# First stage of a two-layer graph kernel: running states in PSUM, copied in pairs by ScalarE, with counts and side jobs spread over three units

## The chip, the cores and the metric

The kernel runs on one core of one Trainium2 chip. The metric is the device time in microseconds (us). Engine names: PE is TensorE, PEld its weight loads, DVE is VectorE, ACT is ScalarE, POOL is GpSimd, SP is SyncE.

## What is computed

Two message-passing layers over 6,250 nodes with 256 features and 200,000 edges sorted by destination:

```python
h = relu(layernorm(x))
e = relu((h[dst] - h[src]) @ theta_w.T + theta_b + h[src] @ phi_w.T + phi_b)
x = x + segment_max(e, dst)                       # 0 where a node has no edge
h = relu(layernorm(x))
aggr = segment_sum(edge_weight[:, None] * h[dst], src) + (1 + eps) * h
h = relu(relu(aggr @ W1 + b1) @ W2 + b2)
x = x + (h - mean(h)) * scale / sqrt(var(h) + 1e-10) + offset
```

## The kernel before

**First stage, the fold.** The edges stand in destination order, 1,563 to a partition; column k holds one edge per partition, 128 edges. POOL issues an indirect gather (L490) that brings the 128 transformed rows of a column from table_b into a slot of gring, a ring of 16 slots filled in batches of four. POOL issues batch n once the fold has used batch n - 4. DVE folds the column: one SCALAR_TENSOR_TENSOR (L1195) takes the state of column k - 1, adds keep0 (0 within a run of one destination, hugely negative at its start) and takes the maximum with the gathered row. The new state stands in sring, an SBUF ring of 16 slots, and SP stores it to HBM in batches of four (store_states). 49 of the columns (RAW) take a row of a_sb in place of a gathered one.

**Beside the fold, a sort.** The second layer needs the edges in source order, so a sorting network runs on the same core in the same stage. It has 193 units; unit u lies between the folds of columns 8 + 8u to 15 + 8u (LEAD is 8, PIECES is 8). After the fold of a unit's column 2, 3 and 4 DVE compares keys (L1141, L1146, L1150), after columns 5 and 6 it exchanges values (COPY_PREDICATED, L1156 and L1160); for that ACT first copies half of the keys into PSUM (partner, L597) and all of the values (valbuf, L601), the latter once keys_sorted and vals_sorted of the unit before have come. 22 of the units are turns: PE transposes keys and values (L842), ACT copies them out (L609), and DVE has nothing but folds.

**Beside both, side jobs.** For i from 0 to 48 the units 3i, 3i + 1 and 3i + 2 (parts 0, 1 and 2 of triple i) carry a block of side work. It makes a_sb's row block from two products, an even job 2i and an odd job 2i + 1: ACT normalises (L640, L549), PE turns (L749), ACT copies (copy_job, L616), PE multiplies (product_job: L754, and for the odd job two bias products L825 and L826), ACT evacuates (evac_job, L620). It also counts edges per node: PE finds four pieces of 512 columns (find_piece, L799; the last is 28 wide) and ACT reduces each with a Sign (count_piece, L579, with a read of the accumulator behind it). Before the change all four pieces lie in part 2, in two banks, found0 and found1.

Each engine runs its own program in order; semaphores join them. `folded[0]` counts the folds, `stored[0][r]` the stores.

Of the kernel before, what the change touches and what calls it, by code (L numbers as in the profile page):

```python
# [81 lines left out]
def two_gnn_layers(nc, x, src, dst, edge_weight, theta_w, theta_b, phi_w, phi_b,  # L82
# [62 lines left out]
    with ctx:  # L145
# [97 lines left out]

        spread_ps = found0
# [28 lines left out]

        keys_built, keys_flipped, partner_copied = sem("keys_built"), sem("keys_flipped"), sem("partner_copied")
# [83 lines left out]
        def _(sp):  # L358
# [183 lines left out]
        def _(act):  # L542
# [29 lines left out]
            def count_piece(l, t, m):  # L572
# [4 lines left out]
                bank = found1 if l else found[q % 2]  # L577
# [34 lines left out]
            def copy_job(q):  # L612
# [3 lines left out]
                act.activation(hst[:, 1, :], side_tp[:, 0:D], ACT.Copy).then_inc(s_copied, 1)  # L616
# [7 lines left out]
            for u, unit in enumerate(UNITS):  # L624
                if unit.kind == "turn":
                    sort_turn(unit)
                else:
                    sort_stage(unit)
                i, part = divmod(u, 3)
                if i < NB and part == 0:  # L630
                    act.wait_ge(raw_stat, 2 * i + 2)
# [13 lines left out]
                if i < NB and part == 2:  # L645
                    copy_job(2 * i)
# [89 lines left out]
        def _(pe):  # L736
# [51 lines left out]
            def find_piece(l, t, m):  # L788
# [3 lines left out]
                if l and q:  # L792
                    pe.wait_ge(counted[l], q)
                elif q >= 2:
# [603 lines left out]
```

## Time and profile before

| | |
|---|---|
| time, median of 3 runs | 4099.59 us (4099.13 to 4101.94) |
| time of the profiled execution | 4111.23 us |
| its span, first to last instruction | 4109.4 us |
| busy: POOL, DVE | 3062.7 us (75%), 3129.6 us (76%) |
| busy: PE, ACT | 2384.1 us (58%), 1665.1 us (41%) |
| gathers of the first stage | 85 to 2022 us |
| gathers of the second layer | 2122 to 4005 us |

Busy time is that of instructions alone. The profiled execution is 11.6 us longer than the median of the timed runs; about 0.2% (8 us) is what a measurement of this kernel can tell from no change.

### The profile page before, as it was taken

The numbers are of one execution on the slowest core, as the hardware profiler recorded it, in microseconds if no ns is written. First come the engines' busy times: TensorE is split into PE (matmuls) and PEld (weight loads), VectorE is DVE, ScalarE is ACT, GpSimd is POOL, SyncE is SP. The second block draws the span as 40 slices with busy tenths as digits, with TensorE's granted clock in tenths as the row PEclk, the third lists the DMA queues.
The fourth block names the chain that finished last, engine by engine and source line by source line (L and its number), as shares of the span: only waits on it lengthen the run. The fifth ranks groups of instructions, "written<-read, shape, count | busy, mean of one in ns | idle before, by whom it ended". The sixth has DMA issues, their size and how long they took to land.

```text
span 4109.4 us, 36359 instructions
## 1 busy us (share of the span) xinstructions
PE 2384.1 (58%) x9009; PEld 1725.9 (42%) x9009; DVE 3129.6 (76%) x6002; ACT 1665.1 (41%) x3657; POOL 3062.7 (75%) x3192
## 2 busy tenths in 40 slices
PE   5334444444444441000078888889888888777786
PEld 5112222222222220000056666667666666655565
DVE  6998888888888887777676666667666667676687
ACT  4344344444444443222164444444444444333335
POOL 6777777777777777777667777777777777777775
PEclk8556565666655655555589999999999999999998
DMA  8666666666666666666656666666666666666664
GB/s 256 204 211 208 206 214 209 211 209 209 212 211 210 209 212 211 205 204 206 196 185 212 213 217 213 217 213 212 213 217 213 216 213 213 213 217 213 216 208 142
DMA packets 302416, 862.20 MB, mean 210 GB/s; under 512 B 65238, under 2 KB 100221, under 8 KB 302205
## 3 DMA queue, kind: packets, MB, share of 16 engines
q0 software_dynamic: 152448, 417.04, 35.0%
q1 hardware_dynamic: 145981, 439.54, 29.3%
q10 hardware_dynamic: 3776, 3.31, 0.2%
q8 instruction: 72, 1.18, 0.1%
q14 instruction: 139, 1.14, 0.1%
HBM read 428.68 MB, written 430.94 MB: 209 GB/s over the span
## 4 chain that ended last, share of the span: by engine, by line
POOL 47%; issue 27%; DVE 12%; DMA 9%; PE 3%; ACT 1%; SPq 0%; DVEq 0%; POOLq 0%; ACTq 0%
POOL gring L534 30%; POOL gring L490 17%; DMA gring<-table_b,src_i 6%; DVE sring L1195 5%; DVE valbuf L1156 2%; DMA gring<-table_hw,keybuf 1%; DVE valbuf L1160 1%; PE partner L754 1%; DVE swap L1141 1%; POOL gring L515 1%; DMA table_b<-rows_n 1%; DVE bn L962 0%; PE found L799 0%; DMA gring<-states,last_i 0%; PE side_tp L904 0%
## 5 line engine op out<-in xcount | busy, mean ns | idle before, releaser
L490 POOL DMA_INDIRECT gring<-table_b,src_i x1514 | 1476.4, 975 | 465.6 <-issue 425.2
L534 POOL DMA_INDIRECT gring<-table_hw,keybuf x1503 | 1425.8, 949 | 477.3 <-issue 449.9
L1195 DVE SCALAR_TENSOR_TENSOR sring<-sring,keep,gring 128x256 f32<-128x256 f32 x1514 | 725.3, 479 | 308.7 <-DMA gring<-table_b,src_i 284.3
L904 PE MATMUL side_tp<-a_sb,src_i 128*128 128x256 f32 x2940 | 789.8, 392 | 201.9 <-DVE src_i L1322 200.9
L904 PE MATMUL partner<-a_sb,src_i 128*128 128x256 f32 x2940 | 763.1, 382 | 0.0
L904 PEld LDWEIGHTS side_tp<-a_sb,src_i 128*128 128x128 f32 x2940 | 548.3, 193 | 405.4 <-DVE src_i L1322 319.8
L1293 DVE SCALAR_TENSOR_TENSOR sring<-sring,valbuf,swap 128x256 f32<-128x256 f32 x781 | 375.5, 481 | 306.9 <-issue 225.3
L904 PEld LDWEIGHTS partner<-a_sb,src_i 128*128 128x128 f32 x2940 | 564.9, 192 | 78.8
L1322 DVE TENSOR_SCALAR src_i<-found,node_half 128x512 f32<-128x512 f32 x735 | 515.0, 744 | 0.2 <-PE partner L904 0.2
L705 ACT ACTIVATE swap<-gring,valbuf 128x256 f32<-128x256 f32 x721 | 300.8, 463 | 498.8 <-DMA gring<-table_hw,keybuf 497.0
L799 PE MATMUL found<-listf,pick 128*128 128x512 f32 (+1 forms) x784 | 389.1, 605 | 94.0 <-DVE pick L1031 75.2
L705 ACT ACTIVATE partner<-gring,valbuf 128x256 f32<-128x256 f32 x392 | 171.5, 470 | 564.6 <-DMA gring<-table_hw,keybuf 564.6
L601 ACT ACTIVATE valbuf<-valbuf 128x1664 f32<-128x1664 f32 x171 | 271.7, 1589 | 313.8 <-DVE valbuf L1160 313.7
L1293 DVE SCALAR_TENSOR_TENSOR sring<-sring,valbuf,partner 128x256 f32<-128x256 f32 x392 | 188.4, 481 | 254.0 <-issue 237.2
L597 ACT ACTIVATE partner<-keybuf 128x832 f32<-128x832 f32 (+3 forms) x173 | 148.6, 860 | 513.6 <-DVE keybuf L1150 430.8
L579 ACT ACTIVATE found<-found,node_half 128x512 f32<-128x512 f32 (+1 forms) x392 | 214.4, 547 | 213.7 <-PE found L799 209.8
L754 PE MATMUL side_mm<-wb_t,hst 128*128 128x256 f32 x196 | 96.9, 647 | 340.1 <-ACT hst L616 340.1
L842 PE MATMUL partner<-ident,keybuf 128*128 128x128 f32 x286 | 66.3, 407 | 369.4 <-DVE keybuf L1150 367.6
L799 PEld LDWEIGHTS found<-listf,pick 128*128 128x128 f32 x784 | 160.4, 227 | 262.8 <-ACT found L579 118.3
L1156 DVE COPY_PREDICATED valbuf<-swap,valbuf 128x832 f32<-128x832 int32 (+3 forms) x173 | 226.3, 1310 | 0.0
L1160 DVE COPY_PREDICATED valbuf<-swap,valbuf 128x832 f32<-128x832 int32 (+3 forms) x173 | 225.6, 1305 | 0.0
L754 PE MATMUL side_mm<-wa_t,hst 128*128 128x256 f32 x196 | 93.7, 628 | 223.0 <-ACT hst L616 223.0
(185 smaller groups left out, 2925.8 us busy)
## 6 DMA issues: line engine op xcount, KB each, us to landing
states<-sring SPq DMA_DIRECT2D x780, 512.0 KB, 3.0
gring<-table_b,src_i POOLq DMA_INDIRECT x1514, 2.9
gring<-table_hw,keybuf POOLq DMA_INDIRECT x1503, 3.1
table_b<-rows_n SPq DMA_DIRECT2D x24, 256.0 KB, 4.5
table_hw<-a_sb SPq DMA_DIRECT2D x24, 256.0 KB, 2.4
out_x<-sring SPq DMA_DIRECT2D x24, 256.0 KB, 2.7
x_sb<-in_x SPq DMA_DIRECT2D x6, 896.0 KB, 14.2
gring<-states,last_i POOLq DMA_INDIRECT x98, 3.1
```

The source lines that it names most:

```text
L490: pool.indirect_dma_start(gring[:, SLOT_OF[k], :], None, table_b, bass.IndirectOffsetOnAxis(ap=src_i[:, k:k + 1], axis=0)).then_inc(gather ...
L534: pool.indirect_dma_start(gring[:, k % SPAN, :], None, table_hw, bass.IndirectOffsetOnAxis(ap=idx1[:, k:k + 1], axis=0)).then_inc(gathered ...
L601: act.activation(moved[:, :], vals[:, :], ACT.Copy).then_inc(vals_copied, 1)
L705: last = act.activation(weighted_row(n, s), row, ACT.Copy, scale=weight[:, k:k + 1])
L754: last = pe.matmul(bank_ap, rows_turned[:, k * P:(k + 1) * P], weights[:, k, :], start=(k == 0), stop=(k == KH - 1 and not more))
L799: pe.matmul(bank[:, 0:w], pick[:, t % 2, :], listf[:, lo:lo + w], start=True, stop=True)\
L904: last = pe.matmul(picked_row(s), onehot[(NB * r + t) % 3][:, s * P:(s + 1) * P], a_sb[:, t, :], start=(t == 0 and s % 2 == 0), stop=(t == ...
L1156: last = dve.copy_predicated(m_hi, scratch(swap_i, at, width, length), v_lo)
L1160: last = dve.copy_predicated(m_lo, scratch(swap_i, at, width, length), v_hi)
L1195: dve.scalar_tensor_tensor(sring[:, k % SPAN, :], sring[:, (k - 1) % SPAN, :], keep0[:, k:k + 1], row, ALU.add, ALU.max).then_inc(folded[0 ...
L1293: dve.scalar_tensor_tensor(sring[:, k % SPAN, :], sring[:, (k - 1) % SPAN, :], keep1[:, k:k + 1], weighted_row(n, s), ALU.mult, ALU.add)\
L1322: dve.tensor_scalar(onehot[q % 3], spread_ps[:, 0:512], node_half[:, t:t + 1], None, ALU.is_equal)\
```

## The change

The running state of the first stage no longer lives in SBUF. It cycles through four places in two PSUM banks, found0 and side_tp (`state(k)`, two columns to a bank). ACT copies two finished states at a time, 128x512, from a bank to sring (`states_upto`). It may copy the pair of columns k and k + 1 once column k + 2 is folded, and the fold of an even column k + 4 waits for that copy (`states_copied`). The wait for a free place in sring moves from DVE to ACT; the stores of SP wait for `states_copied`. `states_upto(c)` copies all pairs that end at column c - 1 or before, and stands ahead of ACT's other work at many places, in one program order.

Since found0 and side_tp are taken, the counting pieces use found1 alone, one at a time, and the turned rows of the side jobs move to the second half of side_mm. A turn now also waits for the evacuation of the job before. The counts of triple i - 1 move from part 2 to parts 0 and 1 of triple i, two pieces in each.

```diff
+        state_ps = [found0, side_tp]
+        side_turn = side_mm[:, D:2 * D]
+        def state(k):
+            return state_ps[k // 2 % 2][:, k % 2 * D:(k % 2 + 1) * D]
...
-                sp.wait_ge(folded[l], BATCHES[n][-1] + 1)
+                if l == 0:
+                    sp.wait_ge(states_copied, BATCHES[n][-1] // 2 + 1)
+                else:
+                    sp.wait_ge(folded[l], BATCHES[n][-1] + 1)
...
+            def states_upto(c):
+                while 2 * pairs_done[0] + 2 <= c and 2 * pairs_done[0] < CP:
+                    k = 2 * pairs_done[0]
+                    n, some = OWNER[k], min(2, CP - k)
+                    act.wait_ge(folded[0], min(k + 3, CP))
+                    if k == BATCHES[n][0] and n >= SLOTS:
+                        act.wait_ge(stored[0][n % SLOTS], states_stored(n - SLOTS))
+                    act.activation(flat(sring[:, k % SPAN:k % SPAN + some, :]), state_ps[k // 2 % 2][:, 0:some * D], ACT.Copy)\
+                        .then_inc(states_copied, 1)
+                    pairs_done[0] += 1
-            def sort_stage(unit):
+            def sort_stage(unit, base):
+                states_upto(base if unit.flips else base - 4)
...
                 last.then_inc(partner_copied, 1)
+                states_upto(base - 2)
                 if n:
                     act.wait_ge(vals_sorted, n)
                 act.activation(moved[:, :], vals[:, :], ACT.Copy).then_inc(vals_copied, 1)
-            def sort_turn(unit):
+            def sort_turn(unit, base):
                 for m in range(8):
+                    states_upto(base - 4 + m)
...
+                if 0 < i <= NB and part == 0:
+                    states_upto(base)
+                    evac_job(2 * (i - 1), a_sb[:, i - 1, :])
...
                 if 0 < i <= NB and part == 0:
-                    evac_job(2 * (i - 1), a_sb[:, i - 1, :])
+                    states_upto(base + 3)
                     copy_job(2 * i - 1)
+                    states_upto(base + 5)
+                    count_piece(0, i - 1, 0)
+                    states_upto(base + 7)
+                    count_piece(0, i - 1, 1)
...
-                if 0 < i <= NB and part == 2:
-                    act.wait_ge(folded[0], LEAD + PIECES * (3 * i + 1) + 3)
+                if 0 < i <= NB and part == 1:
+                    states_upto(base + 2)
+                    count_piece(0, i - 1, 2)
+                    states_upto(base + 4)
+                    count_piece(0, i - 1, 3)
+                    states_upto(base + 5)
+                    act.wait_ge(folded[0], base + 3)
                     evac_job(2 * i - 1, a_sb[:, i - 1, :])
                 if i < NB and part == 2:
+                    states_upto(base)
                     copy_job(2 * i)
+                    states_upto(base + 2)
                     act.wait_ge(s_turned, 2 * i + 1)
                     normal(hst[:, 0, :], i).then_inc(s_norm, 1)
-                    for m in range(4):
-                        count_piece(0, i, m)
+            states_upto(CP + 2)
...
+                if 0 < i <= NB and part == 0:
+                    turn_job(2 * i - 1)
+                    find_piece(0, i - 1, 0)
+                    product_job(2 * i - 1, i - 1)
+                    find_piece(0, i - 1, 1)
+                if 0 < i <= NB and part == 1:
+                    find_piece(0, i - 1, 2)
+                    find_piece(0, i - 1, 3)
...
-                n = OWNER[k]
-                if k == BATCHES[n][0] and n >= SLOTS:
-                    dve.wait_ge(stored[0][n % SLOTS], states_stored(n - SLOTS))
+                if k % 2 == 0 and k >= 4:
+                    dve.wait_ge(states_copied, k // 2 - 1)
...
-                dve.scalar_tensor_tensor(sring[:, k % SPAN, :], sring[:, (k - 1) % SPAN, :],
-                                         keep0[:, k:k + 1], row, ALU.add, ALU.max).then_inc(folded[0], 1)
+                dve.scalar_tensor_tensor(state(k), state(k + 3), keep0[:, k:k + 1], row, ALU.add, ALU.max)\
+                    .then_inc(folded[0], 1)
```

(`state(k + 3)` is the place of column k - 1, since the four places repeat.) The spread of the last state, the shift of the counts and the place of count_up and last_edges follow the same moves.

ACT's program, from the normalisation in part 2 of one triple to part 0 of the next. L579 are the counts, L597 and L601 the copies of keys and values for the sort, L632 the root, L620 and L616 the evacuation and the copy. Before:

```order
L549 ACTIVATE hst<-x_sb,ln 128x256
L579 ACTIVATE found0,signs<-found0,node_half 128x512
L579 ACTIVATE found1,signs<-found1,node_half 128x512
L579 ACTIVATE found0,signs<-found0,node_half 128x512
L579 ACTIVATE found1,signs<-found1,node_half 128x27
L582 ACTIVATE after_row<-found1 128x1
L597 ACTIVATE partner<-keybuf0 128x832
L601 ACTIVATE valbuf1<-valbuf0 128x1664
L632 ACTIVATE raw_std<-raw_mv,ln_eps 128x1
L620 ACTIVATE a_sb<-side_mm 128x256
L616 ACTIVATE hst<-side_tp 128x256
```

The same part 0, up to the first rows of part 1, after the change. L606 are the copies of state pairs, L590 the counts, L623 and L628 the copies for the sort, L648 and L644 the evacuation and the copy, L665 the root:

```order
L606 ACTIVATE sring<-side_tp 128x512
L648 ACTIVATE a_sb<-side_mm 128x256
L665 ACTIVATE raw_std<-raw_mv,ln_eps 128x1
L606 ACTIVATE sring<-found0 128x512
L644 ACTIVATE hst<-side_mm 128x256
L606 ACTIVATE sring<-side_tp 128x512
L590 ACTIVATE found1,signs<-found1,node_half 128x512
L606 ACTIVATE sring<-found0 128x512
L590 ACTIVATE found1,signs<-found1,node_half 128x512
L623 ACTIVATE partner<-keybuf1 128x784
L628 ACTIVATE valbuf1<-valbuf0 128x1664
L606 ACTIVATE sring<-side_tp 128x512
```

Two counts now stand between part 0's copies and the key copy of the next unit, and the pair copy that frees the fold of column 2 of a unit stands right behind the value copy.

PE's program for one triple before, from the even product of part 2 (wb_t) over the turn of the odd job and the counting pieces (L799) to the odd product (wa_t):

```order
L754 MATMUL side_mm<-wb_t,hst 128x256 x2
L749 MATMUL side_tp<-ident,hst 128x128 x2
L799 MATMUL found0<-listf,pick 128x512
L799 MATMUL found1<-listf,pick 128x512
L799 MATMUL found0<-listf,pick 128x512
L799 MATMUL found1<-listf,pick 128x28
L754 MATMUL side_mm<-wa_t,hst 128x256 x2
L825 MATMUL side_mm<-bias_a,ones 128x256
L826 MATMUL side_mm<-bias_a,ones 128x256
```

And after the change (L841 are the counting pieces, L793 the turns, L798 the products):

```order
L798 MATMUL side_mm<-wb_t,hst 128x256 x2
L793 MATMUL side_mm<-ident,hst 128x128 x2
L841 MATMUL found1<-listf,pick 128x512
L798 MATMUL side_mm<-wa_t,hst 128x256 x2
L865 MATMUL side_mm<-bias_a,ones 128x256
L866 MATMUL side_mm<-bias_a,ones 128x256
L841 MATMUL found1<-listf,pick 128x512 x2
L841 MATMUL found1<-listf,pick 128x28
```

The first counting piece now stands between the odd job's turn and its product, and the second behind that product.

## Rows read from the trace of the kernel before

**Rows 1.** Costliest groups of the page: count, busy us and mean ns, idle before, releaser

```profile
L490 POOL DMA_INDIRECT gring<-table_b,src_i x1514 | 1476.4, 975 | 465.6 <-issue 425.2
L534 POOL DMA_INDIRECT gring<-table_hw,keybuf x1503 | 1425.8, 949 | 477.3 <-issue 449.9
L1195 DVE SCALAR_TENSOR_TENSOR sring<-sring,keep,gring 128x256 f32<-128x256 f32 x1514 | 725.3, 479 | 308.7 <-DMA gring<-table_b,src_i 284.3
...
L1293 DVE SCALAR_TENSOR_TENSOR sring<-sring,valbuf,swap 128x256 f32<-128x256 f32 x781 | 375.5, 481 | 306.9 <-issue 225.3
...
L1156 DVE COPY_PREDICATED valbuf<-swap,valbuf 128x832 f32<-128x832 int32 (+3 forms) x173 | 226.3, 1310 | 0.0
```

**Rows 2.** Gathers of line 490: ns min/median/max; idle before them (us, times)

```profile
L490 POOL DMA_INDIRECT gring<-table_b,src_i x1514: 942/949/2018, 85.0 to 2021.6; - x190
...
  DVE sring L1195: 36.0, 118
```

**Rows 3.** Timeline of POOL, 1006 to 1013 us: start, duration

```profile
1007.39 1.18 POOL L490 DMA_INDIRECT gring<-table_b,src_i  x1 [0.30 <-issue]
```

**Rows 4.** Timeline of DVE in the same stretch

```profile
1007.27 0.48 DVE L1195 SCALAR_TENSOR_TENSOR sring<-sring,keep,gring 128x256 f32<-128x256 f32 x1
```

**Rows 5.** Two stretches, fold instructions alone: us, DVE busy (count)

```profile
150.00:1600.00 1450.00, 566.75 (x1184) 0.61 0.64 210
1600.00:2021.00 421.00, 158.08 (x330) 0.52 0.62 205
```

**Rows 6.** 400 to 1600 us by line and shape: count, busy us, mean ns

```profile
L1195 DVE SCALAR_TENSOR_TENSOR sring<-sring,keep,gring 128x256 f32<-128x256 f32 x942 | 451.3, 479 | 184.7 <-DMA gring<-table_b,src_i 171.2 <-DVE sring L1195 0.5 <-issue 0.2
L601 ACT ACTIVATE valbuf<-valbuf 128x1664 f32<-128x1664 f32 x106 | 168.6, 1590 | 160.4 <-DVE valbuf L1160 160.3
...
L597 ACT ACTIVATE partner<-keybuf 128x832 f32<-128x832 f32 x62 | 55.1, 890 | 152.5 <-DVE keybuf L1150 152.5
...
L609 ACT ACTIVATE keybuf<-partner 128x512 f32<-128x512 f32 x51 | 30.2, 599 | 78.8 <-PE partner L842 78.8
L620 ACT ACTIVATE a_sb<-side_mm 128x256 f32<-128x256 f32 x80 | 29.8, 373 | 0.0
```

**Rows 7.** Folds of line 1195: ns min/median/max, first and last start, form

```profile
L1195 DVE SCALAR_TENSOR_TENSOR sring<-sring,keep,gring x1514: 445/479/552, 92.7 to 2026.4; 128x256 f32<-128x256 f32 x190
```

**Rows 8.** Timeline of PE, 960 to 993 us

```profile
964.50 2.08 PE L754 MATMUL side_mm<-wa_t,hst 128*128 128x256 f32 x4 [6.55 <-ACT hst L616]
...
967.52 1.06 PE L826 MATMUL side_mm<-bias_a,ones 1*128 1x256 f32 x2
...
984.04 0.63 PE L749 MATMUL side_tp<-ident,hst 128*128 128x128 f32 x2
```

**Rows 9.** Timeline of PE, 984.3 to 985.9 us: first counting piece

```profile
984.47 1.74 PE L799 MATMUL found<-listf,pick 128*128 128x512 f32 x2
```

**Rows 10.** Timeline of PE, 986.25 to 986.9 us: second counting piece

```profile
986.03 1.02 PE L799 MATMUL found<-listf,pick 128*128 128x512 f32 x2
```

**Rows 11.** Timeline of PE, 760 to 763.2 us: shortest odd product

```profile
760.72 1.13 PE L754 MATMUL side_mm<-wa_t,hst 128*128 128x256 f32 x4 [1.42 <-ACT hst L616]
...
762.32 0.59 PE L826 MATMUL side_mm<-bias_a,ones 1*128 1x256 f32 x2
```

**Rows 12.** Timeline of DVE, 1040 to 1110 us: a unit's columns 2 and 6

```profile
1090.00 0.48 DVE L1195 SCALAR_TENSOR_TENSOR sring<-sring,keep,a_sb 128x256 f32<-128x256 f32 x1
...
1095.83 1.02 DVE L1160 COPY_PREDICATED valbuf<-swap,valbuf 128x832 f32<-128x832 int32 x1
```

**Rows 13.** Timeline of ACT, 982 to 993 us: one counting piece

```profile
986.24 0.66 ACT L579 ACTIVATE found<-found,node_half 128x512 f32<-128x512 f32 x1 [3.63 <-PE found L799]
986.82 0.19 ACT L579 ACTIVATION_READ_ACCUMULATOR found<-found,node_half 128x1 f32 x1
```

**Rows 14.** Stretches of PE: us, busy (count), granted clock PEclk, DMA share, GB/s

```profile
964.00:968.00 4.00, 3.50 (x8) 0.50 0.91 306
```

More of the change, by code:

```diff
@@ L576, in count_piece @@
                 w = PIECE if m < 3 else LAST_PIECE
-                bank = found1 if l else found[q % 2]
+                bank = found1
                 piece = bank[:, 0:w]
@@ L615, in copy_job @@
                     act.wait_ge(s_product, q)
-                act.activation(hst[:, 1, :], side_tp[:, 0:D], ACT.Copy).then_inc(s_copied, 1)
+                act.activation(hst[:, 1, :], side_turn, ACT.Copy).then_inc(s_copied, 1)
             def evac_job(q, target):
@@ L624, in _ @@
             for u, unit in enumerate(UNITS):
+                base = LEAD + PIECES * u
                 if unit.kind == "turn":
-                    sort_turn(unit)
+                    sort_turn(unit, base)
                 else:
-                    sort_stage(unit)
+                    sort_stage(unit, base)
                 i, part = divmod(u, 3)
+                if 0 < i <= NB and part == 0:
+                    states_upto(base)
+                    evac_job(2 * (i - 1), a_sb[:, i - 1, :])
                 if i < NB and part == 0:
+                    states_upto(base + 1)
                     act.wait_ge(raw_stat, 2 * i + 2)
@@ L791, in find_piece @@
                     pe.wait_ge(picked[l], t + 1)
-                if l and q:
+                if q:
                     pe.wait_ge(counted[l], q)
-                elif q >= 2:
-                    pe.wait_ge(counted[l], q - 1)
                 lo = 1 + m * PIECE
                 w = PIECE if m < 3 else LAST_PIECE + 1
-                bank = found1 if l else found[q % 2]
+                bank = found1
                 pe.matmul(bank[:, 0:w], pick[:, t % 2, :], listf[:, lo:lo + w], start=True, stop=True)\
@@ L804, in shift_counts @@
                 pe.wait_ge(cum_made[l], 1)
-                pe.matmul(found[0][:, 0:NB], below[:, :], cum[:, 1:NB + 1], start=True, stop=False)
-                pe.matmul(found[0][:, 0:NB], wrap[:, :], cum[:, 0:NB], start=False, stop=True).then_inc(cum_shifted[l], 1)
+                pe.matmul(found1[:, 0:NB], below[:, :], cum[:, 1:NB + 1], start=True, stop=False)
+                pe.matmul(found1[:, 0:NB], wrap[:, :], cum[:, 0:NB], start=False, stop=True).then_inc(cum_shifted[l], 1)
             def turn_job(q):
                 pe.wait_ge(s_norm, q + 1)
-                if q:
-                    pe.wait_ge(s_copied, q)
-                turn(side_tp, hst[:, 0, :]).then_inc(s_turned, 1)
-            def product_job(q, i):
-                pe.wait_ge(s_copied, q + 1)
                 if q == 0:
@@ L820, in product_job @@
                     pe.wait_ge(s_evac, q)
+                turn(side_turn, hst[:, 0, :]).then_inc(s_turned, 1)
+            def product_job(q, i):
+                pe.wait_ge(s_copied, q + 1)
                 if q % 2 == 0:
@@ L849, in _ @@
                     product_job(2 * i, i)
-                    turn_job(2 * i + 1)
-                if 0 < i <= NB and part == 0:
-                    product_job(2 * i - 1, i - 1)
-                if i < NB and part == 2:
-                    for m in range(4):
-                        find_piece(0, i, m)
-                if u == 3 * NB + 3:
+                if u == 3 * NB + 4:
                     shift_counts(0)
             def spread_carry(l):
-                pe.wait_ge(folded[l], CP)
+                if l == 0:
+                    pe.wait_ge(states_copied, -(-CP // 2))
+                else:
+                    pe.wait_ge(folded[l], CP)
                 turn(tp[0], tail_row).then_inc(tail_turned[l], 1)
@@ L1044, in last_edges @@
                 dve.wait_ge(cum_shifted[l], 1)
-                dve.tensor_tensor(has[:, l, :], cum[:, 1:NB + 1], found[0][:, 0:NB], ALU.is_gt)
+                dve.tensor_tensor(has[:, l, :], cum[:, 1:NB + 1], found1[:, 0:NB], ALU.is_gt)
                 chain(dve.tensor_scalar(last_f[:, :], cum[:, 1:NB + 1], -1.0 - spare, None, ALU.add))
@@ L1071, in _ @@
             chain(dve.tensor_scalar(keep0[:, :], keep0[:, :], -1.0, BIG, ALU.add, ALU.mult))
-            chain(dve.memset(sring[:, SPAN - 1, :], 0.0))
+            chain(dve.memset(state(3), 0.0))
             def prepare0(k):
@@ L1212, in _ @@
                         pick_of(0, t)
-                    if u == 3 * NB + 1 and piece == 7:
+                    if u == 3 * NB + 3 and piece == 7:
                         count_up(0)
-                    if u == 3 * NB + 4 and piece == 7:
+                    if u == 3 * NB + 6 and piece == 7:
                         last_edges(0, P * CP)
```

3 lines of the change are left out of this document (added).

## The prediction

> **What bounds the kernel now.** I read the costliest groups first. POOL's gathers of the first stage, 1,514 at 975 ns, and those of the second layer, 1,503 at 949 ns, cover nearly the whole span, with an idle time before each of some 0.3 us that waits for nothing visible (425.2 and 449.9 us in all) [rows 1]. So a gather costs 0.975 + 0.30 = 1.28 us in the first stage and 1.25 us in the second layer. Of the waits of the first-stage gathers only 36.0 us in 118 cases end with a fold, 0.3 us each, the same gap as elsewhere: the fold never holds POOL up [rows 2]. DVE's folds in turn wait 171.2 us for gathers between 400 and 1600 us [rows 6]. POOL paces the stage; DVE has 171.2 / 1200 = 14% in hand.
>
> Why is a gather 26 ns dearer in the first stage? The median is 949 in both; a tail makes the mean, up to 2018 ns [rows 2]. The gather at 1007.39 took 1.18 us [rows 3], and it began while a fold ran, 1007.27 to 1007.75 [rows 4]. That fold reads two SBUF tensors, its state and the row; the second layer's folds read one of the two from PSUM and its gathers keep 949.
>
> The pace that the stage has to beat: 1,184 folds in 1,450 us from 150 to 1600 us [rows 5], that is 29.39 us for the 24 columns of a triple. 48 triples run with the full side work; the remaining columns behind 1600 us, 330 of them with a gathered row, have none.
>
> **The change, part by part.**
>
> *Shorter gathers.* The fold now reads its state from PSUM, as in the second layer, so gathers should take 949 ns. That is worth 26 ns x 1,514 = 39 us if POOL keeps the pace everywhere, to a triple (23 gathers) 0.6 us: 28.8 in place of 29.4. Behind 1600 us I do count it: 330 x 26 ns = -8.6 us.
>
> *The fold itself.* No row shows a fold with the state both read from and written to PSUM. Nearest: the second layer's fold reads one input from PSUM at 481 ns against 479 [rows 1]. At the far end stands the longest fold of the stage, 552 ns, 73 more than the median [rows 7]. I take 10 ns more, near the 2 that the row gives, since PSUM is now on both sides; a fold shorter than today's is not excluded (445 at the least), but would save no more than DVE's share below. The Trainium skill, "VectorE: DVE Perf Modes", section "The TRN2 errata", speaks against the change: it gives a fixed part of 120 cycles for an operand from PSUM and 58 from SBUF. By that page the fold would be some 65 ns longer, an estimate from its figures at 0.96 GHz, while the row of the second layer shows 2 ns; the sum with it would stand near 4160 where mine stands at 4133.
>
> *ACT's new chain.* 12 pair copies a triple, 128x512 out of PSUM, which L609's copy prices at 599 ns: 7.2 us on an engine with room. What matters is their place. ACT's order now ties it to the fold, and the fold of column 2 of each unit needs the pair that ACT copies behind the value copy of 1.59 us. I follow the loop of a plain triple from V, the moment when the values of part 2 are sorted (prices from rows 6 unless another group is named, times after V):
>
> - value copy to 1.63, pair copy to 2.23, evacuation (372 ns) to 2.60;
> - PE's turn starts at 2.65 (it now waits for that evacuation), and turn and first counting piece take 984.04 to 986.21 on PE, 2.17 [rows 8, 9]: 4.82. The copy of the turned rows lies beside it;
> - the odd product with its bias runs 4.08 us (964.50 to 968.58) [rows 8]: to 8.8;
> - the second counting piece, now behind that product: 1.02 us with matmuls at the higher level [rows 10], 1.74 at the lower [rows 9]: to 9.75 or 10.5. ACT stands before its second count all this time, and behind that count stand, in order, the key copy, the value copy and the pair copy that column 2 of part 1 needs;
> - count 0.66 + 0.19 less the overlap, 0.8 [rows 13]; key copy 0.8 (0.89 less overlap), value copy 1.5, pair copy 0.6, start of the fold 0.05: together 3.75.
>
> Column 2 of part 1 is folded from 13.5 (or 14.2) on. DVE alone would be there at about 11: column 2 of part 0 starts at 2.3, its comparing columns take 6.85 us, the last three folds and the small work 1.9. It waits 2.5 us.
>
> From there DVE leads: from column 2 to sorted values a unit takes 6.85 us (1090.00 to 1096.85) [rows 12] when an exchange takes 1.02 us; with the mean exchange of 1310 ns [rows 1] twice, 7.43. Then value copy, pair copy and start again, 2.25, and part 2's 7.43. So the loop is 13.5 + 7.43 + 2.25 + 7.43 = 30.6 us, 0.1 more for ten folds of 10 ns.
>
> *Which clock level.* The odd product before runs at a granted clock of 0.50, the lower one (1.2 GHz) [rows 14], after PE stood idle 6.55 us [rows 8]. At its shortest it took 760.72 to 762.91, 2.19 us, so nearly all at 2.4 GHz [rows 11]. In the new order 2.2 us of turn and counting run right ahead of it; before, the counting pieces went over to the higher level between 984.47 and 986.03, after even product and turn [rows 8 to 10]. Some products will be shorter in part, so for the 13.5 I take 13.2, nearer the row of 4.08 than that of 2.19. With all of it fast the second count still stands behind the pair copy that waits for column 6 (folded 2.3 + 5.5 after V, copied by 8.4), and the start of column 2 is 8.4 + 0.1 + 3.75 = 12.3.
>
> *Turns.* 15 of the 48 triples have a turn in part 1 or 2. There the eight bare folds are gated by ACT's transposed copies (599 ns each, six and two short ones, between the pair copies). By the same counting a turn in part 1 saves about 1 us, in part 2 next to nothing: 0.15 off the mean loop.
>
> Loop: 13.2 + 17.1 + 0.1 - 0.15 = 30.25 us against 29.39. 0.86 x 48 = +41 us, in which gathers are no longer the limit, so their 0.6 us is lost.
>
> *Plain units behind 1600 us:* value copy, pair copy and start, 2.25, and 7.43: 9.7 us against eight gathers, 8 x 1.25 = 10.0. POOL keeps the pace; the cover is only 0.3 us.
>
> *The end.* The last store and the last state's turn now stand behind one more ACT copy: +0.6 us. The stores' wait is otherwise off the path: a place in sring is needed 16 columns, 20 us, later. Setting up PSUM states costs nothing: one memset for another.
>
> **Sum.** +41 - 8.6 + 0.6 = +33 us. 4111.2 + 33 = 4144 in a profiled execution; less the 11.6 us between profile and median, **4133 us**, between 4108 and 4165 for this case.
>
> **Rivals.**
>
> 1. *POOL keeps the pace.* If the loop comes under 28.8 us, all gathers' 39 us come back: 4060. For it: DVE's 14% in hand, a ring of 16 rows that takes up short waits. Against it: even the fast case is 29.4 by my counting; I would have to be 0.6 us off. Chance 0.16.
> 2. *The fast chain.* Product and counting piece at the higher level: 12.3 in place of 13.2 gives a loop of 29.35, no change for 48 triples, and -8 at the end: about 4090. Between 4070 and 4108. For it the counting pieces, the second of which ran fast behind other work [rows 10]; against it the odd product of 4.08 us [rows 8], in which PE was busy throughout and gained nothing. Chance 0.20.
> 3. *The slow chain.* Product 4.08 and second piece 1.74: 14.2, loop 31.25, +89 us: 4181. 0.11.
> 4. *A dearer fold in PSUM.* At the far end of its bounds, 73 ns more [rows 7] on each of the ten folds of the loop is 0.73 us, 35 us over 48 triples: 4133 + 30 = about 4163. For it: no row has both sides in PSUM. Against it: the 2 ns of the row that has one. Chance 0.08. The page named above would have its time by the same mechanism, near 4160.
>
> **Chances.** My case 0.45, nearly all of it slower by over 0.2%. Faster: 0.16 and over half of rival 2: 0.28. Same: 0.11. Slower: 0.61. The range that leaves out a tenth at each side: 4064 to 4182; my case alone 4108 to 4165.
>
> **What would show it.** Gathers of the first stage with a mean near 949 ns in either case: if not, the tail has another cause than the fold's two SBUF inputs. Fold rows near 490 ns. The chain of waits of DVE's fold: below 1600 us mostly on ACT's pair copy, no longer on gathers, with the longest waits, 2 to 3 us, at column 2 of part 1. POOL then waits visibly for the fold. Folds from 150 to 1600 us: about 1,150 in place of 1,184. Odd products near 4 us, the second counting piece right behind. Behind 1600 us the pace of a gather falls to 1.25. The second layer unchanged. I am wrong if DVE's waits on ACT stay under 1 us a triple (rival 1), if products run at 2.4 GHz (rival 2), or if the folds are much longer than 490 ns (rival 4).

## The result and the profile after

The changed kernel takes 4083.61 us (median of 5 runs, 4080.56 to 4083.73) against 4099.59 (4098.37 to 4101.94) before: a ratio of 0.9959, 95% interval 0.9948 to 0.9971. It is 0.41% faster, some 16 us. The forecast was 4133 us, slower, with 4064 to 4182 as its range: the range holds, the sign is wrong.

The profiled execution after has a span of 4078.8 us. These are its costliest groups of the first stage (columns as in [rows 1]; L501 are the first stage's gathers, L545 the second layer's, L606 the pair copies, L1239 the folds):

```profile
L501 POOL DMA_INDIRECT gring<-table_b,src_i x1514 | 1436.4, 949 | 479.5 <-issue 417.0
L545 POOL DMA_INDIRECT gring<-table_hw,keybuf x1503 | 1421.7, 946 | 477.1 <-issue 450.2
...
L606 ACT ACTIVATE sring<-found 128x512 f32<-128x512 f32 x391 | 233.8, 598 | 308.3 <-DVE side_tp L1239 301.9
...
L1239 DVE SCALAR_TENSOR_TENSOR found<-found,keep,gring 128x256 f32<-128x256 f32 x391 | 190.5, 487 | 84.5 <-DMA gring<-table_b,src_i 77.9
```

The gathers of the first stage fell from 975 ns [rows 1] to 949, the value of the second layer. The group of folds shown takes 487 ns with the state in PSUM on both sides, 8 more than before; the mean of all 1,563 is 490.

Who the folds waited for, over the whole stage, from the view of line 1239, with three of the five forms of the fold (ns min/median/max):

```profile
L1239 DVE SCALAR_TENSOR_TENSOR found<-found,keep,gring x391: 470/491/495, 93.5 to 1998.5; 128x256 f32<-128x256 f32 x196
L1239 DVE SCALAR_TENSOR_TENSOR side_tp<-side_tp,keep,gring x390: 467/485/540, 96.9 to 1997.3; 128x256 f32<-128x256 f32 x195
L1239 DVE SCALAR_TENSOR_TENSOR side_tp<-found,keep,gring x342: 469/492/541, 95.8 to 1999.1; 128x256 f32<-128x256 f32 x171
...
  ACT sring L606: 154.8, 161
  DMA gring<-table_b,src_i: 103.2, 108
```

Before, the folds' idle time ended with gathers and, but for 1.2 us, with nothing else, 284.3 us [rows 1]. Now 154.8 us end with a pair copy and 103.2 with a gather. The fold now has two masters, and POOL's view shows how much of that reaches it:

```profile
L501 POOL DMA_INDIRECT gring<-table_b,src_i x1514: 940/946/2022, 84.6 to 1994.9; - x190
...
  DVE found L1239: 34.4, 92
  DVE side_tp L1239: 23.4, 56
```

57.8 us in 148 cases, of which 0.3 us each are the gap that every gather has; in [rows 2] it was 36.0 in 118. So of 155 us of waits for ScalarE only some 13 us, 57.8 less 148 x 0.305, stop a gather.

Where those 13 us lie is seen from GpSimd's waits in two stretches (total us, times, longest). From 130 to 400 us:

```profile
POOL gring L501 <- DVE found L1239: 9.7, 11, 3.4
POOL gring L501 <- DVE side_tp L1239: 8.7, 8, 3.0
```

And from 400 to 1600 us:

```profile
POOL gring L501 <- DVE found L1239: 21.0, 69, 0.3
POOL gring L501 <- DVE side_tp L1239: 14.0, 46, 0.3
```

Behind 400 us no wait for the fold is longer than the usual 0.3 us. All of the 13 us lie ahead of it, in the first eight of the 48 triples (138 to 385 us), which have no turn among them: the first turn is unit 28.

The pace, as in [rows 5]:

```profile
150.00:1600.00 1450.00, 585.97 (x1197) 0.59 0.65 213
```

1,197 folds in 1,450 us, 29.07 us for 24 columns, where the forecast had about 1,150. The second profile of the kernel before (below) has 1,186, 29.34.

### The profile page after: what moved, and what is told of

It is laid out like the page before. It is cut to its first block, busy times and chain, and to the rows that moved or that the text cites. A ratio compares the mean times of both kernels' runs of the same rounds, so it can differ in the third digit from the quotient of the medians.

```text
span 4078.8 us, 37710 instructions
## 1 busy us (share of the span) xinstructions
PE 2400.7 (59%) x9009; PEld 1712.3 (42%) x9009; DVE 3134.7 (77%) x6002; ACT 2081.5 (51%) x4439; POOL 3018.1 (74%) x3192
## 4 chain that ended last, share of the span: by engine, by line
POOL 38%; issue 29%; DVE 12%; ACT 9%; PE 7%; DMA 5%; DVEq 0%; SPq 0%; ACTq 0%; POOLq 0%
POOL gring L545 29%; POOL gring L501 8%; ACT valbuf L628 3%; DVE found L1239 3%; DVE side_tp L1239 3%; ACT sring L606 2%; DVE valbuf L1205 2%; PE found L841 2%; DMA gring<-table_b,src_i 2%; DVE swap L1186 2%; DMA gring<-table_hw,keybuf 1%; PE side_mm L798 1%; POOL gring L526 1%; PE partner L798 1%; ACT partner L623 1%
## 5 line engine op out<-in xcount | busy, mean ns | idle before, releaser
L501 POOL DMA_INDIRECT gring<-table_b,src_i x1514 | 1436.4, 949 | 479.5 <-issue 417.0
L545 POOL DMA_INDIRECT gring<-table_hw,keybuf x1503 | 1421.7, 946 | 477.1 <-issue 450.2
L949 PE MATMUL partner<-a_sb,src_i 128*128 128x256 f32 x2940 | 763.2, 382 | 0.0
L841 PE MATMUL found<-listf,pick 128*128 128x512 f32 (+1 forms) x784 | 451.4, 664 | 274.0 <-ACT found L590 198.0
L606 ACT ACTIVATE sring<-found 128x512 f32<-128x512 f32 x391 | 233.8, 598 | 308.3 <-DVE side_tp L1239 301.9
L606 ACT ACTIVATE sring<-side_tp 128x512 f32<-128x512 f32 x391 | 232.0, 593 | 306.1 <-DVE found L1239 305.4
L841 PEld LDWEIGHTS found<-listf,pick 128*128 128x128 f32 x784 | 158.3, 234 | 446.6 <-ACT found L590 331.1
L793 PE MATMUL side_mm<-ident,hst 128*128 128x128 f32 x196 | 63.1, 424 | 417.2 <-ACT a_sb L648 400.1
L628 ACT ACTIVATE valbuf<-valbuf 128x1664 f32<-128x1664 f32 x171 | 271.4, 1587 | 50.4 <-DVE valbuf L1205 50.1
L1239 DVE SCALAR_TENSOR_TENSOR found<-found,keep,gring 128x256 f32<-128x256 f32 x391 | 190.5, 487 | 84.5 <-DMA gring<-table_b,src_i 77.9
L590 ACT ACTIVATE found<-found,node_half 128x512 f32<-128x512 f32 (+1 forms) x392 | 214.6, 548 | 55.3 <-PE found L841 55.1
```

The lines of the kernel that those rows point to most:

```text
L501: pool.indirect_dma_start(gring[:, SLOT_OF[k], :], None, table_b, bass.IndirectOffsetOnAxis(ap=src_i[:, k:k + 1], axis=0)).then_inc(gather ...
L545: pool.indirect_dma_start(gring[:, k % SPAN, :], None, table_hw, bass.IndirectOffsetOnAxis(ap=idx1[:, k:k + 1], axis=0)).then_inc(gathered ...
L606: act.activation(flat(sring[:, k % SPAN:k % SPAN + some, :]), state_ps[k // 2 % 2][:, 0:some * D], ACT.Copy)\
L841: pe.matmul(bank[:, 0:w], pick[:, t % 2, :], listf[:, lo:lo + w], start=True, stop=True)\
L949: last = pe.matmul(picked_row(s), onehot[(NB * r + t) % 3][:, s * P:(s + 1) * P], a_sb[:, t, :], start=(t == 0 and s % 2 == 0), stop=(t == ...
L1239: dve.scalar_tensor_tensor(state(k), state(k + 3), keep0[:, k:k + 1], row, ALU.add, ALU.max)\
```

## The experiments

The times in this section stand beside runs of the kernel before on the same chip (4096.8, 4100.4 and 4101.6 us in the three batches), so the ratios are what to compare. A "plain" triple below is one that has no turn in its three units nor in the unit just before; of the 48 triples 23 are plain, 25 touch a turn. Their lengths are worked out from the starts of the folds of columns 8 + 24i and 32 + 24i in each trace.

**The kernel before, profiled again.** No edit.

> The kernel before, profiled once more, unchanged. The first profiled execution took 4111.23 us where the timed runs had a median of 4099.59. If those 11.6 us were that one execution's own, this profile comes out at 4098 to 4103 us; if a profile of this kernel always costs them, near 4111.

4097.45 us, just below the range, and a span of 4095.6: the 11.6 us were that one execution's own. What differs in it is the first stage. Its gathers (columns as in [rows 1]), and its folds from 150 to 1600 us (as in [rows 5]):

```profile
L490 POOL DMA_INDIRECT gring<-table_b,src_i x1514 | 1466.8, 969 | 465.5 <-issue 425.0
```

And the folds:

```profile
150.00:1600.00 1450.00, 569.42 (x1186) 0.61 0.65 211
```

Gathers 969 ns, not 975, and 1,186 folds from 150 to 1600 us, not 1,184. This profile is the fairer base: its last fold starts at 2016.0 us, that of the changed kernel at 1999.1. The difference of 16.9 us is the whole of the 16 us measured.

**e1: no pair copies.**

```diff
-                    act.wait_ge(folded[0], min(k + 3, CP))
+                    if k < SPAN:
+                        act.wait_ge(folded[0], k + 3)
...
-                    act.activation(flat(sring[...]), state_ps[...], ACT.Copy).then_inc(states_copied, 1)
+                    if k < SPAN or k + 2 >= CP:
+                        act.activation(flat(sring[...]), state_ps[...], ACT.Copy).then_inc(states_copied, 1)
...
-                if k % 2 == 0 and k >= 4:
+                if k % 2 == 0 and 4 <= k <= SPAN + 2:
                     dve.wait_ge(states_copied, k // 2 - 1)
```

(The stores wait for the folds in place of the copies.)

> The changed kernel with ScalarE's pair copies left out except the first eight and the last one, so that the fold waits for no copy and the stored states are stale ones (the output is not the reference's). Counts and side jobs stay where the change put them. Theory A, that the pair copies' order on ScalarE takes back part of what the shorter gathers give: gathers stay at 949 ns, GpSimd sets the pace everywhere at 1.25 us a gather, 48 triples at 28.8 us each in place of 29.0, in all 4070 to 4076 us. Rival B, that the copies are hidden and something else (the spread counts, the side jobs' longer waits) holds the 48 triples at 29.0 us: 4081 to 4086 us, no change against the changed kernel.

4067.19 us, 0.9927 (0.9914 to 0.9941), 3 us below theory A's range. Against the changed kernel's 0.9959 the pair copies cost 0.32%, some 13 us. Rival B falls. Who waited for whom, 400 to 1600 us (total us, times, longest):

```profile
DVE found L1246 <- DMA gring<-table_b,src_i: 90.4, 66, 3.9
DVE side_tp L1246 <- DMA gring<-table_b,src_i: 70.0, 48, 4.0
```

The folds wait for gathers alone again, 160 us, as before the change. Plain triples take 29.29 us and the others 28.23, in the mean 28.74: the pace of the gathers, 23 x 1.25 = 28.8.

**e2: the same program with the state in SBUF.**

```diff
         def state(k):
-            return state_ps[k // 2 % 2][:, k % 2 * D:(k % 2 + 1) * D]
+            return rows_n[:, k % 4, :]
```

(with the pair copy reading the same places, and the first memset behind the stores that used them.)

> The changed kernel with its four places for the running state in SBUF (in rows_n, free in this stage) and all else the same: pair copies, waits, counts. The fold reads two SBUF tensors again. Theory A, that a gather that begins while such a fold runs is held up by it: gathers of the first stage back to a mean of about 975 ns, 26 ns x 1514 = 39 us more than the changed kernel where GpSimd is the bound, so 4110 to 4125 us, slower than the kernel before by what the copies cost. Rival C, that the gathers became shorter because the fold moved in time against them (its waits for ScalarE): gathers stay near 949 ns and the time at 4082 to 4088 us.

4108.46 us, 1.0031 (1.0022 to 1.0040). Theory A holds, just below its range. Its gathers:

```profile
L501 POOL DMA_INDIRECT gring<-table_b,src_i x1514 | 1469.8, 971 | 472.9 <-issue 425.9
```

And its folds, with what ended their idle time (us, times):

```profile
L1241 DVE SCALAR_TENSOR_TENSOR rows_n<-rows_n,keep,gring x1514: 438/481/554, 93.3 to 2027.9; 128x256 f32<-128x256 f32 x190
...
  ACT sring L606: 151.8, 175
  DMA gring<-table_b,src_i: 140.1, 128
```

The folds wait for ScalarE as they do in the changed kernel (151.8 against 154.8 us), yet the gathers take 971 ns. So it is the state's place, not the fold's timing, that makes the gathers longer, and this alone is worth 1.0031 - 0.9959 = 0.72%, some 29 us (22 ns x 1,514 = 33). Rival C falls. The extra time lies in the gathers that begin while a fold runs: in e2 these are 590, with a mean of 1,004 ns, and the other 924 have 949; in the changed kernel 603 begin during a fold and have 946. In e2 the fold also writes to SBUF again; the second layer's folds do that too, with one SBUF input, beside gathers of 949 ns [rows 1], so what is left is the second SBUF input. The GPSIMD Engine Reference of the Trainium skill says in "1. Specifications" that GpSimd's SBUF interfaces are shared with VectorE, with contention when a VectorE instruction has two SBUF inputs; the traces agree with it, 971 ns with two SBUF inputs and 949 with one.

**e3: the counts back in part 2.** ScalarE's four count_piece calls and TensorE's four find_piece calls moved back behind the normalisation and the even product of part 2, one bank, no pair copy between:

```diff
                     normal(hst[:, 0, :], i).then_inc(s_norm, 1)
+                    for m in range(4):
+                        count_piece(0, i, m)
```

> The changed kernel with all four counting pieces of a block back in part 2, as before, but in the one bank that is left, with no pair copy between them. Theory A, that a long piece of ScalarE's program between two pair copies stops the fold: ScalarE is held for some 7 us behind the normalisation, the fold of column 6 of part 2 waits 3 to 4 us, of which part 0 gives back about 2 (no count behind the odd product), 1 to 2 us a triple: 4110 to 4165 us. Rival D, that the place of the counts does not matter: 4081 to 4087 us.

4310.4 us, 1.0523 (1.0507 to 1.0539), far beyond what I expected of it. ScalarE's timeline of one part 2 (start, us, engine, line; L560 the normalisation, L590 the counts, L606 the pair copies):

```profile
1006.95 0.65 ACT L560 ACTIVATE hst<-x_sb,ln 128x256 f32<-128x256 f32 x1
1011.00 0.66 ACT L590 ACTIVATE found<-found,node_half 128x512 f32<-128x512 f32 x1 [3.40 <-PE found L835]
...
1013.94 0.66 ACT L590 ACTIVATE found<-found,node_half 128x512 f32<-128x512 f32 x1 [2.16 <-PE found L835]
...
1018.38 0.26 ACT L590 ACTIVATE found<-found,node_half 128x27 f32<-128x27 f32 x1 [0.72 <-PE found L835]
...
1018.70 0.60 ACT L606 ACTIVATE sring<-side_tp 128x512 f32<-128x512 f32 x1
```

From 1007.6 to 1018.7 us ScalarE does nothing but four counts, because with one bank each piece (2.07 us) begins only when the count before it has ended. PE's timeline:

```profile
1009.05 1.92 PE L835 MATMUL found<-listf,pick 128*128 128x512 f32 x2
1011.83 2.07 PE L835 MATMUL found<-listf,pick 128*128 128x512 f32 x2 [0.87 <-ACT found L590]
1014.77 2.08 PE L835 MATMUL found<-listf,pick 128*128 128x512 f32 x2 [0.87 <-ACT found L590]
```

And the granted clock in the third of these, columns as in [rows 14]:

```profile
1014.00:1017.00 3.00, 2.08 (x2) 0.50 0.31 87
```

The clock stayed at the lower level, 1.2 GHz, and I had left out the even product of 2 us that stands ahead of the first piece. From column 2 to sorted values part 2 takes 13.7 us in plain triples in place of 7.7, the ring has no free place left (the gathers' waits for the fold come to 274.6 us, against 57.8), and a triple takes 33.8 us. The direction was right and the size three to nine times too small. With a single bank for the counts it is their spread that makes the states in PSUM affordable at all; how they would do in part 2 with two banks was not tried.

**e4: the second count later.** In ScalarE's program the second and third count stand in part 1, the fourth in part 2; in TensorE's only the fourth piece moves. The edit also drops `states_upto(base + 7)`: the copy of the pair that waits for column 6 now stands behind the key copy of the next unit, no longer ahead of it.

```diff
                     count_piece(0, i - 1, 0)
-                    states_upto(base + 7)
-                    count_piece(0, i - 1, 1)
...
                     states_upto(base + 2)
-                    count_piece(0, i - 1, 2)
+                    count_piece(0, i - 1, 1)
                     states_upto(base + 4)
-                    count_piece(0, i - 1, 3)
+                    count_piece(0, i - 1, 2)
...
+                if 0 < i <= NB and part == 2:
+                    states_upto(base + 4)
+                    count_piece(0, i - 1, 3)
```

> The changed kernel with ScalarE's second count moved out of part 0 to part 1, behind the key, value and pair copies of that unit; the third follows in part 1, the fourth in part 2. TensorE's program moves only the fourth counting piece. Theory A, the second count, which waits for the piece behind the odd product, is what delays the pair copy before column 2 of part 1: that wait goes, a plain triple falls from 30.05 to about 29.3 us and the mean over 48 triples from 29.0 to 28.75 to 28.85, 4070 to 4079 us. Rival F, the pair copies cost by their sheer number and by the value copy ahead of them: the time stays at 4080 to 4087 us.

4073.16 us, 0.9931 (0.9918 to 0.9945): faster than both kernels, a further 0.28% or 11 us, in theory A's range. The folds' waits for ScalarE from 400 to 1600 us (total us, times, longest) in the changed kernel:

```profile
DVE side_tp L1239 <- ACT sring L606: 114.9, 108, 4.0
...
DVE found L1239 <- ACT sring L606: 8.4, 21, 0.5
```

And in e4:

```profile
DVE side_tp L1241 <- ACT sring L606: 40.8, 76, 1.8
...
DVE found L1241 <- ACT sring L606: 27.0, 30, 2.2
```

123 us became 68, and the longest wait 1.8 and 2.2 us, not 4.0. From column 2 of part 0 to column 2 of part 1 a plain triple needs 9.25 us in place of 10.83, and 28.87 in all in place of 30.05. The other triples rise from 28.03 to 28.68, as they have less to catch up.

ScalarE's key copy (L623) and pair copy behind column 6 in e4, in one part 0:

```profile
1008.45 0.87 ACT L623 ACTIVATE partner<-keybuf 128x784 f32<-128x784 f32 x1
1010.70 0.60 ACT L606 ACTIVATE sring<-found 128x512 f32<-128x512 f32 x1 [1.37 <-DVE side_tp L1241]
```

So e4 takes three things out from between column 6 of part 0 and column 2 of part 1: the second count, its wait for its piece, and the key copy, which in plain triples starts 1.15 us before column 6 is folded in the mean, where in the changed kernel it starts 2.18 us after. From the end of that fold to column 2 it is 3.13 us in place of 4.96.

**e5: also the value copy in two halves.**

```diff
-                act.activation(moved[:, :], vals[:, :], ACT.Copy).then_inc(vals_copied, 1)
+                act.activation(moved[:, 0:CT // 2], vals[:, 0:CT // 2], ACT.Copy)
+                states_upto(base)
+                act.activation(moved[:, CT // 2:CT], vals[:, CT // 2:CT], ACT.Copy).then_inc(vals_copied, 1)
```

> As e4, and the value copy of each sorting unit in two halves with the pair copy of the columns just folded between them, so that column 2 of a unit no longer waits behind 1.59 us of value copy. Theory A: the waits of 0.3 to 0.5 us at column 2 of every unit go too, the rest of the copies' price; GpSimd sets the pace nearly everywhere, 4066 to 4074 us, near the kernel without pair copies (4067). Rival G, that the second fixed cost of the split copy (some 0.2 us, 171 times) on ScalarE and the later end of the value copy weigh as much: 4074 to 4084 us, not faster than e4.

4071.77 us, 0.9928 (0.9915 to 0.9942). It cannot be told from e4's 0.9931: inside theory A's range, but the intervals overlap almost wholly, so whether the split gives anything stays open. The mean of 48 triples, 28.71 us, is that of e1 without any pair copies (28.74), so by this measure nothing is left to gain there.

**e6: the second piece ahead of the odd product.**

```diff
                     find_piece(0, i - 1, 0)
-                    product_job(2 * i - 1, i - 1)
                     find_piece(0, i - 1, 1)
+                    product_job(2 * i - 1, i - 1)
```

> The changed kernel with one step of TensorE's program swapped: the second counting piece goes ahead of the odd product in place of behind it; ScalarE's program is untouched. Theory A, that the second count waits for a piece that stands behind 4 us of odd product: the piece is ready before column 6 is folded, the count runs behind its pair copy, column 2 of part 1 starts 0.6 to 0.9 us earlier in a plain triple, 4074 to 4081 us. Rival H, that the odd product is not what the count waits for (ScalarE is held by the fold's own progress): 4081 to 4087 us.

4083.92 us, 0.9956 (0.9942 to 0.9969): no change against 0.9959, and in rival H's range. ScalarE's waits for a piece, all four counts, 400 to 1600 us, in the changed kernel:

```profile
ACT found L590 <- PE found L841: 28.5, 20, 2.3
```

And in e6:

```profile
ACT found L590 <- PE found L841: 27.1, 45, 1.7
```

The time is rival H's, but its reason does not hold. The second count alone waits for its piece in 14 of the 23 plain triples of the changed kernel, 20.1 us in all; in e6 in 21, but 7.5 us. Column 2 of part 1 starts 10.52 us behind column 2 of part 0 in place of 10.83, and a plain triple takes 29.63 us in place of 30.05. So the piece behind the product did delay the fold, by some 0.3 us where theory A had 0.6 to 0.9. It does not reach the time, since the other triples take 28.45 us in place of 28.03 and the mean stays, 29.02 against 29.00; a gain of 2 or 3 us in all would be within the interval.

Of the 1.83 us that e4 saves behind column 6, e6 saves 0.46 (4.50 in place of 4.96). How the rest divides between the count, what was left of its wait and the key copy that e4 lets go ahead was not tried singly; nor was the move of the last count.

**e7 and e8: a shorter lead for the gathers.** The same edit in the changed kernel (e7) and in the kernel before (e8):

```diff
-                if n >= SLOTS:
-                    pool.wait_ge(folded[0], GATHERS[n - SLOTS][-1] + 1)
+                if n >= SLOTS - 1:
+                    pool.wait_ge(folded[0], GATHERS[n - SLOTS + 1][-1] + 1)
```

> The changed kernel with GpSimd allowed only three batches ahead of the fold in place of four (batch n waits for batch n - 3): 12 of the ring's 16 columns are used. A batch of gathers takes 5.0 us, its landing 3, its folds 4 to 5, so of a turn of the ring (15.0 us for three batches) 2 to 3 us are left as slack in place of 7 to 8. Theory A, that the ring carries the excess of a plain triple (30.05 us) over to the triples with a turn (28.03), so that 48 triples run at the mean: with the slack gone each plain triple and each wait for ScalarE of 3 to 4 us stops GpSimd, 0.5 to 1 us a triple, 4105 to 4135 us, and POOL's waits for the fold grow well above 58 us. Rival J, that triples with a turn are quick by themselves, whatever the ring: 4082 to 4092 us.

> The kernel before with the same limit of three batches ahead. Theory A: its vector engine waits for gathers, not for ScalarE, and its long units are those with exchanges of 2.0 us (10.3 us against 9.8 for the gathers), so it loses less than the changed kernel does: 4102 to 4118 us. Rival J: no change, 4096 to 4102 us.

e7: 4119.05 us, 1.0041 (1.0028 to 1.0055), that is 0.82% or 34 us slower than the changed kernel. e8: 4101.45 us, 1.0002 (0.9993 to 1.0011), no change: in rival J's range and just below theory A's. The gathers' waits for the fold in e7:

```profile
  DVE found L1239: 60.5, 89
  DVE side_tp L1239: 24.9, 35
```

85.4 us in 124 cases against 57.8 in 148: less the usual gaps 48 us in place of 13. With four batches of lead the changed kernel's uneven triples are levelled out; with three they are not, and its gain is gone. Behind 400 us, where the changed kernel's gathers had no wait beyond the usual gap, those of e7 have some 26 us. Plain triples then take 30.48 us and the others 29.20. The kernel before has no waits for ScalarE to level and does not need the fourth batch.

## Why the prediction was wrong

**Shorter gathers: right.** 949 ns, and e2 shows the cause, the state's place, SBUF or PSUM. Worth 29 us, against the 39 that I took from a profile whose gathers were 6 ns above those of the second one.

**The fold in PSUM: right.** 10 ns more was the term; the medians are 485 to 492 against 479, 6 to 13 ns more. Rival 4 did not come. The Trainium skill, "VectorE: DVE Perf Modes", section "The TRN2 errata", states a fixed part of 120 cycles from PSUM against 58 from SBUF; an estimate from these figures is 65 ns more, and the rows do not show it.

**The loop of a plain triple: right in length, and in its reason for 14 of 23.** From sorted values to column 2 of part 1 the term was 13.2 us; 2.29 + 10.83 = 13.1 were measured over 23 plain triples. The two segments to sorted values, 7.43 each, came out at 7.05 and 7.69, and the piece between them, 2.25, at 2.19. In all 30.05 against 30.4. The second count starts 9.6 us after the values are sorted, against the 9.45 that 13.2 less 3.75 supposes. In 14 of the 23 it waits for its piece as forecast, 1.4 us in the mean. Triple 28 is one of them, with exchanges of 1.02 us and a product at the lower clock level (3.91 us, granted clock 0.50). Its second count on ScalarE, and the fold of column 2 of part 1:

```profile
936.68 0.66 ACT L590 ACTIVATE found<-found,node_half 128x512 f32<-128x512 f32 x1 [2.09 <-PE found L841]
```

```profile
940.24 0.49 DVE L1239 SCALAR_TENSOR_TENSOR side_tp<-found,keep,a_sb 128x256 f32<-128x256 f32 x1 [3.19 <-ACT sring L606]
```

In the other nine it is column 6 that comes last. The odd product took 3.08 us in the mean of all triples, not the 3.8 that 13.2 supposes: rival 2's clock came in part, though 11 of the 48 products kept the 3.9 us of the lower level. PE's timeline of the part 0 of triple 31, which has a turn two units later:

```profile
1015.61 0.66 PE L793 MATMUL side_mm<-ident,hst 128*128 128x128 f32 x2 [6.63 <-ACT a_sb L648]
1016.06 1.92 PE L841 MATMUL found<-listf,pick 128*128 128x512 f32 x2
1017.77 1.91 PE L798 MATMUL side_mm<-wa_t,hst 128*128 128x256 f32 x4
1019.61 0.86 PE L865 MATMUL side_mm<-bias_a,ones 1*128 1x256 f32 x2
1020.32 0.59 PE L866 MATMUL side_mm<-bias_a,ones 1*128 1x256 f32 x2
1020.84 1.12 PE L841 MATMUL found<-listf,pick 128*128 128x512 f32 x2
```

And the granted clock around the product (columns as in [rows 14]):

```profile
1016.00:1018.00 2.00, 2.00 (x5) 0.50 0.83 311
1018.00:1020.00 2.00, 2.00 (x5) 0.50 0.58 186
1020.00:1022.00 2.00, 1.96 (x6) 1.00 0.88 313
```

From 1020 us on, in the last of the bias products and the second piece (1.12 us), PE runs at the higher level, 2.4 GHz, after turn, first piece and the product itself at the lower. Here the time that this saved was not on the path; what stood on it is seen from ScalarE:

```profile
1021.68 0.60 ACT L606 ACTIVATE sring<-found 128x512 f32<-128x512 f32 x1 [2.12 <-DVE side_tp L1239]
1022.18 0.66 ACT L590 ACTIVATE found<-found,node_half 128x512 f32<-128x512 f32 x1
...
1022.84 0.88 ACT L623 ACTIVATE partner<-keybuf 128x784 f32<-128x784 f32 x1
1023.64 1.58 ACT L628 ACTIVATE valbuf<-valbuf 128x1664 f32<-128x1664 f32 x1
1025.12 0.59 ACT L606 ACTIVATE sring<-side_tp 128x512 f32<-128x512 f32 x1
```

Column 6 was folded at 1021.6 us, after an exchange of 1.89 us, and then follow without a gap the pair copy, the second count, the key copy, the value copy and the pair copy, 4.0 us, after which column 2 of part 1 starts at 1025.74. In the mean of the plain triples column 6 is folded 8.15 us after the values are sorted, where I had 7.8 at an exchange's short length, and what follows the start of the second count takes 3.5 us, where I had 3.75. That these nearly cancel is luck.

**The step that failed: "0.86 x 48 = +41 us".** It charges every one of 48 triples with the length of a plain one, less 0.15 us for turns, against a mean of 29.39 us. Mean lengths by kind of triple, worked out from the starts of the folds:

| us per triple | plain (23) | touching a turn (25) | all 48 |
|---|---|---|---|
| before, first profile | 29.79 | 29.00 | 29.37 |
| before, second profile | 29.76 | 28.79 | 29.25 |
| changed | 30.05 | 28.03 | 29.00 |
| e4 | 28.87 | 28.68 | 28.77 |

First, the plain triples of before were longer than the mean: the change costs them 0.29 us, not 0.86. Second, the others, for which I had found next to no saving from the turn, run at 28.03 us, below even the gathers' pace of 28.8. They can, since the ring is 16 columns deep: POOL keeps gathering through a plain triple in which the fold falls behind, and in the unit with a turn, where DVE has nothing but eight folds to do, the fold takes the backlog. The eight columns of such a unit take 6.55 us in the mean, where those of the other units take 10.1 and eight gathers 10.0. Of the 48 triples 18 have such a unit, three of them in part 0, which I had left out. The mean over both is what counts, and it lies 0.2 us above the gathers' floor. e7 shows that the ring does this: with the lead cut to three batches the mean rises by 0.81 us to 29.81, while the same cut does nothing to the kernel before. So 23 x 0.29 - 25 x 0.76 = -12 us stands in place of +41.

In order of time the same -12 us read more plainly. The first eight triples, all plain and in a row, fill the ring with rows not yet folded, and then the fold's pace is that of the stage: 30.92 us each against 29.42 in the second profile of before, +12 us. The other 40, among which a turn comes every two or three triples, run at the gathers' pace, 28.62 against 29.22, -24 us, and in them no gather waits beyond the usual gap. The long loop of the prediction is real, but it sets the pace for eight triples and not for 48.

The sign that I had named for rival 1, waits for ScalarE under 1 us a triple, did not come either: they are some 3 us a triple, 154.8 in all, as in my own case, and yet the time is not. What the fold waits for does not tell whether the gathers wait; only POOL's own waits do.

By its time, about 4090, rival 2 came nearest, but its clock came only in part, and column 2 of part 1 stood at 13.1 us, not at its 12.3. Rival 1 named the ring, which was the reason; its 4060 would have needed a mean of 28.8 and the whole 39 us. **Behind 1600 us** the forecast of -8.6 us came out at -5.1 (376 columns in 467.9 us against 473.0 in the second profile), again for the gathers' 969 ns. **The second layer** is unchanged: its gathers 946 ns against 949.

The sum as it should read, against the second profile: -12 for the 48 triples, -5 behind them, 16.9 us to the last fold, of 16 measured. By the experiments the same splits into -29 us for the single SBUF input (e2) and +13 for the pair copies (e1).

## What to carry to other kernels

When one engine paces a stage and a deep ring stands before the next, charge the next engine's waits over a whole period of its uneven work, not triple by triple: only the mean above the pace reaches the time, as long as no run of slow pieces is longer than the ring can bridge, and what cutting the ring's depth costs tells how near that is. Here a VectorE instruction that reads two SBUF tensors cost GpSimd's gathers 22 ns each in the mean, and one of the two in PSUM was worth an extra copy on an engine with room: 29 us against 13. When that copy has to follow the consumer closely, the order of ScalarE's program decides: keep the other long work on either side of it, and move one piece of work at a time, so that its own length and its wait can be told apart.

## What was not expected

A profile of one execution was 11.6 us above the median of the same kernel while a second was within some 2 us; 10.4 of the 13.8 us between the two spans lay in the first stage, with gathers of 975 against 969 ns. One such profile is a weak base for a term of 6 ns times 1,514.
